# A rebuilt head (six-step softplus, ternary split on the scalar engine, another order) and layer norms in two halves, in an eight-block transformer kernel

## The diff under test

The softplus of both Mamba blocks goes from eight VectorE steps per half to six, with the first polynomial factor made by ScalarE and a predicated copy for the choice between polynomial and logarithm. The ternary split takes the absolute value and the sign on ScalarE, and VectorE quantises the absolute value alone. Taps of the convolutions are made ahead of the first layer norm on GpSimd, `project_in(1)` comes ahead of `project_rows(0)`, and the load order follows. Statistics, reciprocal root and scaling of every layer norm go by two halves of four tiles, and the statistics of a half are put behind the residual updates of its tiles.

```diff
         nat = W[:, 0:6144]
         m = Region(W)
         m.at = w_free + 2048
-        wb = m.take(3072).bitcast(BF16)
-        tq1 = m.take(3072).bitcast(BF16)
+        wabs = m.take(3072).bitcast(BF16)
+        wsign = m.take(3072).bitcast(BF16)
         assert m.at <= dn_free
-        tq2 = W[:, 0:3072].bitcast(BF16)
+        tq = W[:, 0:3072].bitcast(BF16)
+        TERN_PARTS = ((slice(0, 4096), slice(0, 64)), (slice(4096, 6144), slice(64, 96)))
...
         def ln_out(k, t):
             return zrow[:, 0, t, 0:DIM] if k == 7 else Z[:, t, :]
-        def ln_vector(dve, link, k, between=lambda: None):
-            for t in range(NT):
+        def ln_stats(dve, link, k, half):
+            mine = range(4 * half, 4 * half + 4)
+            for t in mine:
                 nc.vector.bn_stats(stats[:, t, :], X[:, t, :]).then_inc(S("dve_chain"), 1)
-            link.count += NT
+            link.count += 4
             dve.wait_ge(S("dve_chain"), link.count)
-            for t in range(NT):
+            for t in mine:
                 nc.vector.bn_aggr(mv[:, t, :], stats[:, t, :]).then_inc(S("ln_mv"), 1)
-            between()
-            dve.wait_ge(S("ln_rstd"), k + 1)
-            for t in range(NT):
-                nc.vector.tensor_scalar(ln_out(k, t), X[:, t, :], mv[:, t, 0:1], rstd[:, t:t + 1],
-                                        ALU.subtract, ALU.mult).then_inc(S("z_done"), 1)
+
+        def ln_apply(dve, k):
+            for half in range(2):
+                dve.wait_ge(S("ln_rstd"), 2 * k + half + 1)
+                for t in range(4 * half, 4 * half + 4):
+                    nc.vector.tensor_scalar(ln_out(k, t), X[:, t, :], mv[:, t, 0:1], rstd[:, t:t + 1],
+                                            ALU.subtract, ALU.mult).then_inc(S("z_done"), 1)
         def ln_gpsimd(pool, link, k):
-            pool.wait_ge(S("ln_mv"), NT * (k + 1))
-            link(nc.gpsimd.tensor_scalar(vpe[:], mv[:, :, 1], LN_EPS, None, ALU.add))
-            nc.gpsimd.tensor_tensor(rstd[:], vpe[:], col("mhalf"), ALU.pow).then_inc(S("ln_rstd"), 1)
+            for half in range(2):
+                at = slice(4 * half, 4 * half + 4)
+                pool.wait_ge(S("ln_mv"), NT * k + 4 * half + 4)
+                link(nc.gpsimd.tensor_scalar(vpe[:, at], mv[:, at, 1], LN_EPS, None, ALU.add))
+                nc.gpsimd.tensor_tensor(rstd[:, at], vpe[:, at], col("mhalf")[:, at], ALU.pow).then_inc(S("ln_rstd"), 1)
...
             for t in range(2):
                 act.wait_ge(S("sp_in"), 2 * l + t + 1)
-                nc.scalar.activation(dA[:, t, :], delta[l][:, t, :], ACT.Abs).then_inc(S("sp_abs"), 1)
+                nc.scalar.activation(dA[:, t, :], delta[l][:, t, :], ACT.Abs).then_inc(S("sp_exp"), 1)
             for t in range(2):
-                act.wait_ge(S("sp_abs"), 2 * l + t + 1)
+                act.wait_ge(S("sp_exp"), 6 * l + t + 1)
                 nc.scalar.activation(dBu[:, t, :], dA[:, t, :], ACT.Exp, scale=-1.0).then_inc(S("sp_exp"), 1)
+                act.wait_ge(S("sp_exp"), 6 * l + 2 * t + 3)
+                nc.scalar.activation(hC[:, t, :], dBu[:, t, :], ACT.Identity, scale=1.0 / 3.0,
+                                     bias=col("mhalf")[:, 0:1]).then_inc(S("sp_exp"), 1)
             nc.scalar.activation(Aneg, col(f"alog{l}").rearrange("p (t n) -> p t n", t=2), ACT.Exp).then_inc(S("a_done"), 1)
             for t in range(2):
-                act.wait_ge(S("sp_exp"), 2 * l + t + 1)
                 nc.scalar.activation(hst[:, t, :], dBu[:, t, :], ACT.Ln, bias=1.0).then_inc(S("sp_ln"), 1)
         def softplus_vector(dve, link, l):
+            small = lambda t: dA[:, t, :].bitcast(mybir.dt.uint32)
             for t in range(2):
-
-                dve.wait_ge(S("sp_exp"), 2 * l + t + 1)
-                e, q, mk, d = dBu[:, t, :], hC[:, t, :], dA[:, t, :], delta[l][:, t, :]
-                link(nc.vector.scalar_tensor_tensor(q, e, -1.5, e, ALU.add, ALU.mult))
-                link(nc.vector.scalar_tensor_tensor(q, q, 3.0, e, ALU.add, ALU.mult))
+                e, q = dBu[:, t, :], hC[:, t, :]
+                dve.wait_ge(S("sp_exp"), 6 * l + 2 * t + 3)
+                link(nc.vector.tensor_scalar(dA[:, t, :], e, 2.0 ** -7, None, ALU.is_lt))
+                dve.wait_ge(S("sp_exp"), 6 * l + 2 * t + 4)
+                link(nc.vector.tensor_tensor(q, q, e, ALU.mult))
+                link(nc.vector.scalar_tensor_tensor(q, q, 1.0, e, ALU.add, ALU.mult))
+            for t in range(2):
+                d, log = delta[l][:, t, :], hst[:, t, :]
                 dve.wait_ge(S("sp_ln"), 2 * l + t + 1)
-                link(nc.vector.tensor_scalar(mk, e, 2.0 ** -7, None, ALU.is_lt))
-                link(nc.vector.scalar_tensor_tensor(q, q, 1.0 / 3.0, hst[:, t, :], ALU.mult, ALU.subtract))
-                link(nc.vector.tensor_tensor(q, q, mk, ALU.mult))
-                link(nc.vector.tensor_tensor(q, q, hst[:, t, :], ALU.add))
-                link(nc.vector.scalar_tensor_tensor(d, d, 0.0, q, ALU.max, ALU.add))
+                link(nc.vector.copy_predicated(log, small(t), hC[:, t, :]))
+                link(nc.vector.scalar_tensor_tensor(d, d, 0.0, log, ALU.max, ALU.add))
                 ins = nc.vector.tensor_tensor(du[l][:, t, :], d, u[l][:, t, :], ALU.mult)
                 if l:
                     link(ins)
...
             nc.vector.tensor_scalar(Aneg, Aneg, -1.0, None, ALU.mult).then_inc(S("delta_done"), 1)
             if l == 0:
-                dve.wait_ge(S("sp_in"), 4)
+                dve.wait_ge(S("u_done"), 3)
                 nc.vector.memset(dAp.rearrange("p (b l) -> p b l", b=BATCH)[:, :, 0:1], 0.0).then_inc(S("delta_done"), 1)
...
             project_in(pe, 0)
             for t in range(2):
                 convolve(pe, 0, t, 2 * t)
-            project_rows(pe, 0)
+            pe.wait_ge(S("ld_mw"), 96)
+            project_in(pe, 1)
+            project_rows(pe, 0, 0)
+            pe.wait_ge(S("u_done"), 2)
             project_steps(pe, 0, 0)
-            pe.wait_ge(S("ld_m1"), 48)
-            project_in(pe, 1)
             convolve(pe, 1, 0, 4)
             convolve(pe, 1, 1, 6)
-            project_rows(pe, 1)
-            pe.wait_ge(S("u_done"), 4)
-            project_steps(pe, 1, 4)
-            pe.wait_ge(S("sp_in"), 4)
+            project_rows(pe, 1, 6)
+            pe.wait_ge(S("sp_in"), 2)
+            project_steps(pe, 1, 0)
...
         def mamba0_scalar(act):
             pad(act, 0)
-            for t in range(2):
-                activate(act, 0, t, 2 * t)
-            rows_to_sbuf(act, 0)
+            ternary_split_scalar(act, 0)
+            activate(act, 0, 0, 0)
+            ternary_split_scalar(act, 1)
+            activate(act, 0, 1, 2)
+            pad(act, 1)
+            rows_to_sbuf(act, 0, 0)
             steps_to_sbuf(act, 0, 0)
             softplus_scalar(act, 0)
-            pad(act, 1)
             for t in range(2):
                 activate(act, 1, t, 4 + 2 * t)
-            rows_to_sbuf(act, 1)
-            steps_to_sbuf(act, 1, 4)
+            rows_to_sbuf(act, 1, 6)
+            steps_to_sbuf(act, 1, 0)
             act.wait_ge(S("wq_done"), 1)
-            act.dma_start(tern_dram, tq2).then_inc(S("tern_out"), 16)
+            act.dma_start(tern_dram, tq).then_inc(S("tern_out"), 16)
             act.wait_ge(S("delta_done"), 2)
...
+        def taps_gpsimd(l):
+            nc.gpsimd.memset(xpad[l][:, :, :, 0:DCONV - 1], 0.0).then_inc(S("taps"), 1)
+            cwl = col(f"conv_w{l}").rearrange("p (t k) -> p t k", t=2)
+            for t in range(2):
+                for k in range(DCONV):
+                    nc.gpsimd.tensor_tensor(taps[l][:, t, k, :], ident[:], cwl[:, t, k:k + 1].to_broadcast([P, P]),
+                                            ALU.mult).then_inc(S("taps"), 1)
+
...
                 xv = X[:, 2 * b:2 * b + 2, :].rearrange("p a n -> p (a n)")
                 nc.vector.scalar_tensor_tensor(xv, ps[:, 4 + b, :], tanh_g[:, l:l + 1], xv, ALU.mult,
                                                ALU.add).then_inc(S("xm_done"), 1)
-            dve.wait_ge(S("xm_done"), BATCH * (l + 1))
+                if b % 2:
+                    dve.wait_ge(S("xm_done"), BATCH * l + b + 1)
+                    ln_stats(dve, link, 2 * l + 1, b // 2)
...
                     update(0)
             if f == 1:
                 mean_square(1)
+            dve.wait_ge(S("x_done"), NT * f + 4)
+            ln_stats(dve, link, 2 * f + 2, 0)
             update(1)
             dve.wait_ge(S("x_done"), NT * (f + 1))
+            ln_stats(dve, link, 2 * f + 2, 1)
...
         def ternary_vector(dve, link):
-            dve.wait_ge(S("ld_t"), 32)
             g3 = lambda v: v.rearrange("p (g k) -> p g k", k=GROUP)
             wide = lambda v: v.rearrange("p (g o) -> p g o", o=1).to_broadcast([P, 96, GROUP])
-            link(nc.vector.tensor_copy(wb, nat))
-            link(nc.vector.tensor_reduce(gsum, g3(wb), AX.X, ALU.add, apply_absolute_value=True))
```

(96 more changed lines are left out.)

## What the kernel has to compute

```python
x = x + tanh(g_xattn[0]) * mamba0(ctx_1024, layernorm(x), ...)
x = x + tanh(g_ffn[0]) * moe_sigmoid(layernorm(x), ...)
x = x + tanh(g_xattn[1]) * mamba1(ctx_1024, layernorm(x), ...)
x = x + tanh(g_ffn[1]) * ternary_ffn(layernorm(x), ...)
... # layers 2 and 3 in the same way: attention2, fp8_ffn, attention3, moe_softmax

def mamba(h, z, ...):                      # 4 x 256 tokens, 256 inner channels, 16 states
    u = silu(causal_conv4(in_proj_w @ h) + conv_b)
    dt_low, Bm, Cm = split(x_proj_w @ u)
    delta = softplus(dt_proj_w @ dt_low + dt_proj_b)
    # for each of 16 states: state = state * exp(delta * A) + delta * u * Bm; y += state * Cm
    return (y + D * u) * silu(z)

def ternary_quant(w):                      # bfloat16, groups of 64
    scale = clip(mean(abs(w_g)), 1e-8, None)
    w_hat = clip(round(w_g / scale), -1, 1) * scale
    return w + (w_hat - w)
```

## Baseline

| what | value |
|---|---|
| time, median of 3 runs (lowest to highest) | 1041.7 us (1039.58 to 1047.06) |
| time of the profiled execution | 1044.17 us |
| span of the profiled execution | 1042.4 us |
| mean granted TensorE clock | 0.869 |
| busy TensorE / VectorE / ScalarE / GpSimd | 839.0 / 698.1 / 390.9 / 417.0 us |
| share of TensorE / VectorE / GpSimd in the chain that ended last | 47% / 18% / 11% |

### Profiler output for the unedited kernel

One profiled execution on the slowest core, in us unless ns is written; L12 is line 12 of the kernel. 1 busy time (PEld: TensorE's weight loads), 2 busy tenths in 40 slices (PEclk: granted clock), 3 DMA queues, 4 the chain that ended last, 5 costly groups with the idle time before them and its releaser, 6 DMA issues.

```text
span 1042.4 us, 12920 instructions
## 1 busy us (share of the span) xinstructions
PE 839.0 (80%) x4202; PEld 528.8 (51%) x4202; DVE 698.1 (67%) x1136; ACT 390.9 (37%) x824; POOL 417.0 (40%) x295
## 2 busy tenths in 40 slices
PE   5887898850688899888489887999884886979993
PEld 2332333340566777677377544555543675645661
DVE  5995999979788889888766554667845546412222
ACT  1433222340334444443255542465550531103331
POOL 4005666400466666666239602333520242232331
PEclk8985888975799999999789896899997996889997
DMA  5102212763022221221020011314126001051114
GB/s 206 45 1 108 74 60 81 282 219 88 0 81 81 81 81 43 78 80 40 0 72 1 31 61 40 119 33 134 34 65 221 12 1 61 22 189 64 46 49 149
DMA packets 28099, 81.67 MB, mean 78 GB/s; under 512 B 3313, under 2 KB 17153, under 8 KB 26529
## 3 DMA queue, kind: packets, MB, share of 16 engines
q1 hardware_dynamic: 25648, 73.25, 20.7%
q0 software_dynamic: 2256, 6.18, 1.7%
q10 hardware_dynamic: 144, 1.57, 0.4%
HBM read 65.64 MB, written 17.35 MB: 80 GB/s over the span
## 4 chain that ended last, share of the span: by engine, by line
PE 47%; DVE 18%; issue 15%; POOL 11%; DMA 3%; ACT 3%; SPq 1%; DVEq 0%; POOLq 0%; ACTq 0%
PE ps L511 6%; POOL M L674 4%; PE ps L1686 4%; PE ps L1327 4%; PE ps L1690 3%; PE ps L390 3%; PE ps L504 3%; PE ps L1728 3%; PE ps L894 2%; DVE M L643 2%; POOL ZT L977 2%; PE ps L1346 2%; DVE M L651 2%; POOL slot_scratch L1212 1%; PE ps L1604 1%
## 5 line engine op out<-in xcount | busy, mean ns | idle before, releaser
L782 PE MATMUL ps<-W,F 128*128 128x256 f32 x544 | 152.3, 406 | 54.4 <-POOL F L737 33.0
L782 PEld LDWEIGHTS ps<-W,F 128*128 128x128 f32 x544 | 103.2, 199 | 86.6 <-DVE W L850 39.5
L585 POOL TENSOR_TENSOR M<-M 128x1024 f32<-128x1024 f32 x32 | 75.2, 2352 | 100.6 <-DVE M L465 53.6
L681 POOL TENSOR_TENSOR W<-W,M 128x1024 f32<-128x1024 f32 x32 | 75.4, 2356 | 84.5 <-DVE M L651 84.5
L1757 ACT ACTIVATE N<-ps 128x512 f32<-128x512 f32 x128 | 69.5, 595 | 86.6 <-PE ps L1690 86.6
L814 ACT ACTIVATE F<-ps 128x128 f32<-128x128 f32 x136 | 37.7, 277 | 149.7 <-PE ps L782 149.6
L643 DVE TENSOR_TENSOR_SCAN M<-ps,M 128x512 f32<-128x512 f32 x64 | 78.0, 1219 | 21.4 <-POOL M L674 21.4
L1686 PE MATMUL ps<-M,W 32*128 32x256 f32 x512 | 78.8, 443 | 16.3 <-DVE W L1784 11.1
L1778 DVE TENSOR_REDUCE W<-ps 128x4 f32<-128x1024 f32 x64 | 78.1, 1221 | 12.5 <-PE ps L1690 9.2
L769 PE MATMUL ps<-W,F 128*128 128x256 f32 x272 | 83.8, 391 | 0.0
L1690 PE MATMUL ps<-W,M 32*128 32x256 f32 x512 | 83.8, 424 | 0.0
(11 more groups left out here) (279 smaller groups left out, 1723.8 us busy)
## 6 DMA issues: line engine op xcount, KB each, us to landing
M<-dbl_scratch SPq DMA_DIRECT2D x48, 512.0 KB, 4.0
W<-in_gu SPq DMA_DIRECT2D x1, 4800.0 KB, 16.2
W<-in_gu SPq DMA_DIRECT2D x1, 4352.0 KB, 14.4
att_scratch<-W SPq DMA_DIRECT2D x32, 128.0 KB
slot_scratch<-in_slots SPq DMA_DIRECT2D x1, 3999.0 KB, 18.7
M<-slot_scratch SPq DMA_DIRECT2D x3, 1032.0 KB, 9.4
W<-in_gu SPq DMA_DIRECT2D x2, 1536.0 KB, 6.9
W<-in_dn SPq DMA_DIRECT2D x1, 2176.0 KB, 19.1
```

The source lines that it names most:

```text
L585: nc.gpsimd.tensor_tensor(dBu[:, t, :], du[0][:, t, :], Bb[:, par, :], ALU.mult).then_inc(S("dBu_rdy"), 1)
L681: nc.gpsimd.tensor_tensor(u[1][:, t, :], u[1][:, t, :], hC[:, t, :], ALU.add).then_inc(S("y1_acc"), 1)
L782: last = nc.tensor.matmul(up, ztt[:, par, c, :], gu[:, c, s, :], start=(c == 0), stop=(c == DC - 1))
```

## Expected

The head was taken as bound by two strands ending before Mamba 0's first scan. Gains of 17, 5 and 12 us sum to 34, 1041.7 to about 1008; less a few for the root, 1010 us, 8 in 10 between 998 and 1025.

## Measured

Faster: a run takes 2.9% less time than it did.

The changed kernel takes 1012.08 us (median of 4 runs, 1006.27 to 1014.4) against 1040.64 us before (4 runs, 1038.39 to 1047.06): a ratio of 0.9712 with a 95% interval from 0.9673 to 0.9751, which is some 29 us faster. The profiled execution is the fastest of the four, 1006.27 us with a span of 1004.5 us, at a mean granted clock of 0.891 (0.869 in the profile before).

A forecast was written before the change was run, and what follows sets the result against it.

The forecast's parts named there:

- The head: Before Mamba 0's first scan: both strands shorten, so the scan starts near 70 us instead of 87.17, about 17 us gained.
- The two strands: Head: VectorE's normalising, ternary weights and softplus, and ScalarE's step-size copies at 83.54 us, must both end before the first scan.
- ScalarE's new work: Head: absolute values and signs of 6144 columns, 6.7 us each, 13.3 in all, mostly while TensorE convolves.
- The second softplus: Mamba 1, alone on VectorE between layer norm and router: four removed operations give about 5 us.
- The layer norms: Seven exposed norms, each losing most of a 2.12 us reciprocal-root wait: about 1.7 us each, 12 in all.
- The deduction for the reciprocal root: Layer norms: a few us off the sum, as a half-size root may cost the whole one's 1.68 us.
- The way to a slower kernel: Head and norms: ScalarE's 13.3 us cancel the new order's gain, two serial roots lengthen norms; about 1055 us; slower by over 1%: 0.02.

## Review

### Why the prediction was right in its outcome, and where its sum was off

**The main cause.** The kernel got faster because the first scan of Mamba 0 starts 19.5 us earlier, at 67.71 instead of 87.17 us, while the 16-state loop behind it kept its length (129.81 and 129.76 us; in the kernels with a part put back it took 128.1 to 131.9). The scan waits for two strands of work. ScalarE's last step-size copy came forward from 84.65 to 64.57 us, by the new order and by taps (the convolutions' filter weights as matrices, which GpSimd makes) that are ready early; VectorE's softplus came forward from 78.6 to 65.2, by the ternary split and the shorter softplus. Each of three parts is needed for the whole gain: with the old order alone put back the first scan came at 82.06 and the kernel took 1025.12 us; with the ternary quantisation alone put back on VectorE, 74.63 and 1016.88 us; with both, 79.94 and 1024.29 us, which is the later strand and not the sum of the shifts; with the taps alone put back, 74.60 and 1020.44 us. The shorter softplus and the new load order were not put back by themselves; the traces show the softplus at 14.1 us on VectorE (51.04 to 65.16) instead of 18.9 (59.70 to 78.6).

**The head, forecast at 17 us.** The two strands were right, and the milestones came out a little earlier than said: ternary weights at 51.1 us (53 forecast), softplus at 65.2 (67), last copy at 64.6 (68), first scan at 67.7 (70). One part had no term in the forecast, the taps that are ready early. They are worth 6.9 us of the scan's start, so that the 17 us came so near to the measured 19.5 is in part luck. One term was too large, ScalarE's new work, 13.3 us from 1.11 us per 1024 columns; in the trace absolute values and signs of 6144 columns, each in a piece of 4096 columns and one of 2048, take 5.42 and 5.41 us, 10.8 in all, or 0.90 us per 1024 columns. That points to a fixed part in each activation, which six rows of 1024 columns would pay six times and two pieces pay twice. The Trainium skill, ScalarE: Activation LUTs, section What ACT_TABLE_LOAD costs, gives an activation with immediate scale and bias as 186 ns and 0.833 ns per column, with 93 ns of overlap between two. By that, the two pieces take an estimated 5.40 us; the trace, with 5.42, agrees.

**The second softplus, forecast at 5 us.** Measured 4.8 us: VectorE's stretch from the norm to the router fell from 20.75 to 15.95 us. Its predicated copies take 1.33 to 1.34 us each, hardly more than the 1.22 of the operations that they replace.

**The layer norms, forecast at 12 us: this is the step that failed.** It counted seven norms, each exposed and each worth about 1.7 us. With whole norms put back alone the kernel took 1020.85 us, so all halves together give about 7.5 us (worked out from the ratios 0.9784 and 0.9712, whose intervals leave some 5 us of room). The traces show why the count was wrong. The second and third norm gave 1.8 and 1.7 us, as forecast. The fifth was scaled 1.4 us sooner, of which 0.6 were left at TensorE's query projection, since a projection ahead of it ran in 4.75 instead of 4.08 us. The sixth gave nothing, since VectorE waits there for the maxima of TensorE's scores. The seventh and eighth together gave 6.1 us, 26.83 to 20.75, of which some 2.3 belong to the clock (below). And the fourth lost 3.1 us, 10.43 to 13.56: behind it on VectorE stands a copy of the identity matrix that took only 0.2 us, but TensorE's transposes of the ternary weights wait for it, and the early statistics stood ahead of it. With the statistics of that norm alone put behind the copy the stretch was 10.30 us again, while the time, 1010.28 us, did not differ measurably from that of the changed kernel: in its profile the 3 us are gained down to the fp8 weights and lost behind them, in code that is the same in both.

**The deduction for the reciprocal root**, a few us taken off the sum in case a root of half the size costs as much as a whole one, was not needed: 128x4 takes 1.04 us and 128x8 took 1.67. What was taken off for it, and the head's 2.5 us above its forecast, stood in by chance for the norms that gave nothing.

**The way to a slower kernel** that the forecast named, at 1055 us (a sum without the 5 us of the second softplus), was a ScalarE that the split delays by as much as the new order frees it, with two full roots in each norm. It did not come about: the split ran between 14.5 and 27.7 us, nearly all of it while TensorE was busy with the first convolution (12.30 to 26.31), and the strand still ended 20 us earlier. With both the order and the quantisation put back, ScalarE's copy ended 2.1 us earlier than with the order alone, so the split costs that strand about 2 us there; with the new order kept and the quantisation alone put back, the copy ended at 64.39 instead of 64.57, and it costs 0.2.

**The total.** 1010 us was forecast, inside a range from 998 to 1025, and 1012.08 was measured. The profiled spans differ by 37.9 us, more than the medians' 28.6. Three stretches, in which TensorE ran at another granted clock before and after, make 9.5 us and fit that gap: the first part of attention 2 (5.2 us), the seventh and eighth norm (2.3) and the last router (2.0). It was not shown that the other executions lack them.

### What to carry to other kernels

Where a stage starts behind two engines, read the end of both strands: the gain of shortening one ends at the other, here after some 6 us (84.65 - 78.6) where ScalarE's strand alone is shortened, and at once where VectorE's alone is, and only shortening both gave 19.5. When work is pulled forward on an in-order engine, look at the small instructions that it now stands ahead of: a copy of 0.2 us was what TensorE waited for, and 3.5 us of statistics ahead of it cost 3.1. Count a saved wait only where that engine's wait is the last to end; of seven norms, two gave next to nothing and one lost.

### What the runs showed of the hardware that was not expected

**The clock comes back at different moments in one and the same code.** The granted clock in the first 18 us of the head loop of attention 2, before and after (stretch, its length, busy time of PE, PEld, DVE, ACT and POOL with instructions, granted clock, DMA share, GB/s):

```profile
625.41:633.41 8.00, 6.11 (x34) 3.86 (x38) 3.92 (x4) 0.00 (x0) 1.48 (x4) 0.50 0.23 69
633.41:639.41 6.00, 5.48 (x44) 3.88 (x42) 3.02 (x4) 1.32 (x3) 0.00 (x0) 0.50 0.00 0
639.41:643.41 4.00, 4.00 (x26) 1.67 (x20) 1.85 (x3) 1.94 (x4) 0.00 (x0) 0.50 0.00 0
```

```profile
600.56:608.56 8.00, 6.14 (x38) 4.01 (x42) 3.92 (x4) 0.00 (x0) 1.48 (x4) 0.53 0.22 68
608.56:614.56 6.00, 5.48 (x52) 3.31 (x46) 4.01 (x4) 2.17 (x4) 0.00 (x0) 0.77 0.00 0
614.56:618.56 4.00, 4.00 (x51) 2.27 (x50) 2.78 (x3) 2.45 (x5) 1.01 (x2) 1.00 0.00 0
```

TensorE idles 3.8 us ahead of both and then does the same work. Before, it stays at 1.2 GHz (0.50) through all three stretches; after, it is at 2.4 GHz (1.00) in the third. From the start of the loop to the first work on the fp8 weights it took 88.26 us before (713.67 - 625.41) and 83.09 after (683.65 - 600.56), which is the whole 5.2 us of that stage. Whether this is chance or comes with the halved norms was not tried: from the last mean square of the ternary block to the fp8 weights it took 125.1 us before and 124.7 with whole norms put back alone, but 119.2 to 122.2 in the six kernels with halved norms.

In the seventh and eighth norm and the router behind them two cases are seen in kernels with one and the same code there. With the order of the head put back these norms took 23.06 us and TensorE's value product 10.08; with the taps put back they took 20.75 and 7.17, as in the changed kernel. The lines are the product and the router's first matmuls, with the order put back, then with the taps put back:

```profile
845.08 10.08 PE L1904 MATMUL ps<-M,ZT 128*128 128x256 f32 x32 [0.70 <-ACT ZT L342]
...
862.98 7.01 PE L1078 MATMUL ps<-F,ZT 128*128 128x16 f32 x32 [0.69 <-ACT ZT L342]
```

```profile
844.52 7.17 PE L1904 MATMUL ps<-M,ZT 128*128 128x256 f32 x32 [0.74 <-ACT ZT L342]
...
860.12 5.02 PE L1078 MATMUL ps<-F,ZT 128*128 128x16 f32 x32 [0.69 <-ACT ZT L342]
```

The mean granted clock of the stretch was 0.74 with the order put back and 0.92 with the taps put back. Kernels that differ only in the head, 760 us earlier, so differ by some 4 us at the end (2.3 and 2.0) through the clock, as much as many a change is worth. Of the six profiles with halved norms, four took 22.9 to 23.1 us for these norms and two, the changed kernel's among them, 20.75. What decides between the two was not tried.

**A broadcast operand keeps a bfloat16 operation at half pace.** In the head after, multiplying 6144 columns by a scale that is repeated over 64 columns took 6.56 us, and multiplying them by the signs, column by column, 3.36. The Trainium skill, VectorE: DVE Perf Modes, section What auto-detection actually checks, asks for 16-bit operands with a step of one for the faster mode; the trace agrees.
